# Masks of both layers in one landing space, feed-forward weights issued first, four units of codes loaded earlier, in a fused two-layer transformer kernel

### Which function is being tuned?

```python
h = _L0_tok_ref(L0_tok_log_dt, L0_tok_Lambda, x, 1024)       # state-space mixer: 256 rows a core
h = jnp.concatenate([h, txt], axis=1)                        # 154 text rows a core
h = h + _L0_attn_ref(_layernorm(h), L0_attn_weight, L0_attn_mask)
h = h + _L0_ffn_ref(_layernorm(h), ...)                      # quantised gate, up, down
h = h + _L1_attn_ref(_layernorm(h), L1_attn_mask, L1_attn_weight, L1_attn_bias)
h = h + _L1_ffn_ref(_layernorm(h), ...)                      # NF4 codes, absmax, rank-16 terms

# _L0_attn_ref, and _L1_attn_ref alike (1024 x 1024, blocks of 32 x 32)
block_mask = mask.reshape(nb, 32, kb, 32).astype(jnp.float32).sum(axis=(1, 3)) > 0
out = jnp.einsum('bsk,nk->bsn', data, weight * elem_mask)

# _L1_ffn_ref (H = 2752)
vals = NF4[codes] * jnp.repeat(absmax, 64)                   # for w_up and w_down
x2 = jax.nn.relu(x1 @ w_up + b_up + x1 @ w_up_lora_a @ w_up_lora_b)
y2 = x2 @ w_down + b_down + x2 @ w_down_lora_a @ w_down_lora_b
```

### Which lines change?

All sixteen mask chunks land in layer 1's weight space, the second eight each after the sum of the chunk eight before it. The three feed-forward weight loads no longer wait for the mask sums, and stand earlier in GpSimd's order. SyncE waits for the gate and up weights before it issues layer 1's masks; the down weights and the constants used late get semaphores of their own. The codes of units 4 to 7 are issued once layer 0 has projected, ahead of those of units 2 and 3. The table of orders is new (about half of it is shown).

```diff
-    "load_ffn": (403,),
+    "load_ffn": (368,),
-    "switch": (834,),
-    "mask_off": (840, 906, 929, 952, 974, 1006, 1074, 1112),
+    "switch": (920,),
+    "mask_off": (931, 952, 972, 992, 1013, 1078, 1098, 1119),
-    "moments0": (354, 418, 598, 805),
+    "moments0": (94, 176, 584, 719),
-    "smooth": (718, 862, 1029, 1184),
+    "smooth": (704, 875, 1034, 1185),
-    "gate_and_up": (999, 1138, 1210, 1342),
+    "gate_and_up": (1000, 1139, 1212, 1349),
-    "down_product": (1282, 1410, 1456, 1638),
+    "down_product": (1283, 1389, 1436, 1618),
-    "projection2": (1478, 1514, 1561, 1602, 1672, 1717, 1752, 1788, 1835, 1882, 1918, 1964, 2000),
+    "projection2": (1459, 1494, 1535, 1582, 1652, 1697, 1733, 1780, 1815, 1862, 1898, 1933, 1969),
-    "copy_rows3": (1883, 1976, 2048, 2108),
+    "copy_rows3": (1863, 2030, 2048, 2085),
...
         for u in range(AHEAD, AHEAD + READY):
             load_codes(u)
-        for u in range(AHEAD, AHEAD + 3):
-            if u < AHEAD + 2:
-                nc.sync.wait_ge(limited[-1], u - 1)
-            else:
-                nc.sync.wait_ge(unpacked, AHEAD)
-            load_absmax(u)
+
+    def load_ready_absmax():
+
+        for n, (count, arrived) in enumerate(((AHEAD - 1, limited[-1]), (AHEAD, limited[-1]), (AHEAD, unpacked))):
+            nc.sync.wait_ge(arrived, count)
+            load_absmax(AHEAD + n)
...
     def load_mask(k):
 
+        if k >= KC:
+            nc.sync.wait_ge(summed, k - KC + 1)
         nc.sync.dma_start(masks[k], io[f"am{k // KC}"][k % KC]).then_inc(mask_loaded[k], 16)
...
-        mask_space = [hs[:, t] for t in range(TXT_TILES, TILES)] + [xsg[:], xsu[:]]
-        mask_space += [w_gu.rearrange("p a k n -> p (a k n)").bitcast(F32)[:, D * i:D * (i + 1)] for i in range(4)]
-        mask_space += [w_attn[1][:, k] for k in range(KC)]
+        mask_space = 2 * [w_attn[1][:, k] for k in range(KC)]
...
             load_constants(smooth_consts, (ig, "ig"), (iu, "iu"))
-            load_constants(consts, (sg, "sg"), (su, "su"), (ii, "ii"), (sd, "sd"), (bias, "ab1"))
+            load_constants(inner_consts, (sg, "sg"), (su, "su"), (ii, "ii"))
+            sp.wait_ge(ffn_loaded, 16 * 2)
             for k in range(KC, 2 * KC):
                 prep["load_mask"](k)
             for k in range(KC, 2 * KC):
                 prep["load_weight"](k)
+            load_constants(consts, (sd, "sd"), (bias, "ab1"))
             sp.wait_ge(mix["k_taken"], TOK_ROWS // P)
             sp.wait_ge(prep["spread"], 2 * KC)
-            for u in range(AHEAD):
-                unpack["load"](u)
+            for u in range(2):
+                unpack["load_codes"](u)
+            unpack["load_absmax"](0)
             load_lora()
             sp.wait_ge(proj_done[0], TILES)
             unpack["load_ready"]()
+            for u in range(AHEAD):
+                if u >= 2:
+                    unpack["load_codes"](u)
+                if u >= 1:
+                    unpack["load_absmax"](u)
+            unpack["load_ready_absmax"]()
...
             def load_ffn(t, q, i):
 
-                pool.wait_ge(prep["summed"], KC)
                 G.dma_start(wg, io["wg"].rearrange("(k p) n -> p k n", p=P)).then_inc(ffn_loaded, 16)
                 G.dma_start(wu, io["wu"].rearrange("(k p) n -> p k n", p=P)).then_inc(ffn_loaded, 16)
-                G.dma_start(wd[:], io["wd"].rearrange("(k p) n -> p k n", p=P)).then_inc(ffn_loaded, 16)
+                G.dma_start(wd[:], io["wd"].rearrange("(k p) n -> p k n", p=P)).then_inc(down_loaded, 16)
```

More of the change, by code:

```diff
@@ L129 @@
     "empty_left": (0,),
[L130 to L138, removed]
@@ L152 @@
-    "moments1": (670, 730, 968, 1137),
-    "inverse_root1": (691, 763, 996, 1158),
-    "normalise_ffn": (704, 780, 1008, 1170),
-    "smooth": (718, 862, 1029, 1184),
-    "amax_and_scales": (764, 918, 1074, 1229),
-    "to_integers": (811, 955, 1112, 1266),
-    "switch": (834,),
-    "mask_off": (840, 906, 929, 952, 974, 1006, 1074, 1112),
-    "turn_quantised": (915, 1040, 1178, 1313),
-    "copy_turned": (954, 1056, 1195, 1326),
-    "gate_and_up": (999, 1138, 1210, 1342),
-    "scale_gate_up": (1040, 1180, 1281, 1388),
@@ L164 @@
[L164 to L171, removed]
-    "down_product": (1282, 1410, 1456, 1638),
-    "scale_down": (1311, 1433, 1512, 1677),
-    "add_ffn": (1336, 1460, 1527, 1691),
@@ L175 @@
[L175 to L180, removed]
-    "projection2": (1478, 1514, 1561, 1602, 1672, 1717, 1752, 1788, 1835, 1882, 1918, 1964, 2000),
[L182 to L195, removed]
-    "copy_rows3": (1883, 1976, 2048, 2108),
+    "mixer": (54, 115, 148, 222, 262, 312, 356, 452),
@@ new lines @@
+    "sum_mask": (94, 126, 253, 282, 295, 308, 417, 430, 677, 718, 734, 751, 777, 790, 803, 874),
+    "moments0": (94, 176, 584, 719),
+    "spread_sum": (107, 139, 266, 321, 325, 328, 443, 446, 703, 731, 747, 887, 891, 894, 898, 901),
+    "sum_blocks": (112, 144, 270, 326, 331, 396, 480, 486, 906),
+    "inverse_root0": (116, 198, 606, 749),
+    "normalise0": (143, 269, 617, 764),
+    "position_turns": (156,),
+    "turn_rows0": (157, 283, 642, 886),
+    "mask_first": (196, 210, 298, 382, 396, 408, 530, 543),
@@ new lines @@
+    "copy_rows0": (218, 450, 655, 905),
+    "block_sines": (229,),
+    "position_sines": (332,),
+    "position_exps": (352,),
+    "load_ffn": (368,),
+    "projection0": (410, 445, 572, 607, 698, 744, 779, 814, 850, 917, 965, 1053, 1089),
+    "block_factors": (422,),
+    "right_factors": (428,),
+    "mixer_half": (531, 658),
+    "take_tables": (532,),
+    "take_rows": (572, 707),
+    "add_projection0": (644, 744, 886, 1125),
+    "moments1": (656, 798, 900, 1138),
+    "inverse_root1": (678, 820, 921, 1160),
@@ new lines @@
+    "normalise_ffn": (690, 861, 932, 1171),
+    "smooth": (704, 875, 1034, 1185),
+    "amax_and_scales": (762, 925, 1079, 1230),
+    "to_integers": (816, 966, 1116, 1268),
+    "switch": (920,),
+    "mask_off": (931, 952, 972, 992, 1013, 1078, 1098, 1119),
+    "turn_quantised": (952, 1041, 1180, 1314),
+    "copy_turned": (966, 1057, 1196, 1328),
+    "gate_and_up": (1000, 1139, 1212, 1349),
+    "scale_gate_up": (1042, 1181, 1282, 1397),
+    "silu": (1058, 1197, 1313, 1423),
+    "gate_times_up": (1140, 1229, 1321, 1434),
@@ new lines @@
+    "clip": (1159, 1267, 1342, 1449),
+    "smooth_inter": (1170, 1278, 1361, 1473),
+    "amax_inter": (1211, 1298, 1382, 1488),
+    "to_integers_inter": (1226, 1320, 1407, 1512),
+    "turn_inter": (1252, 1343, 1424, 1530),
+    "copy_turned_inter": (1277, 1353, 1430, 1543),
+    "down_product": (1283, 1389, 1436, 1618),
+    "scale_down": (1312, 1413, 1474, 1642),
+    "add_ffn": (1335, 1448, 1489, 1656),
+    "moments2": (1362, 1502, 1523, 1694),
+    "inverse_root2": (1383, 1524, 1544, 1716),
@@ new lines @@
+    "normalise2": (1394, 1535, 1583, 1727),
+    "add_bias": (1408, 1554, 1597, 1760),
+    "turn_rows2": (1412, 1571, 1640, 1768),
+    "copy_rows2": (1430, 1620, 1653, 1781),
+    "projection2": (1459, 1494, 1535, 1582, 1652, 1697, 1733, 1780, 1815, 1862, 1898, 1933, 1969),
+    "bend0": (1500, 1548, 1817, 1887),
+    "limit0": (1548, 1568, 1830, 1905),
+    "bend1": (1569, 1596, 1850, 1925),
+    "limit1": (1587, 1609, 1865, 1944),
+    "bend2": (1608, 1631, 1899, 1964),
+    "add_projection2": (1629, 1734, 1852, 2005),
@@ L197 @@
+    "limit2": (1655, 1675, 1924, 1983),
+    "bend3": (1676, 1695, 1945, 2003),
+    "limit3": (1715, 1752, 1963, 2039),
+    "times_absmax": (1735, 1803, 1984, 2059),
+    "moments3": (1771, 1792, 1884, 2018),
+    "inverse_root3": (1793, 1827, 1906, 2040),
+    "normalise3": (1804, 1874, 2017, 2059),
+    "turn_rows3": (1851, 2004, 2035, 2073),
+    "copy_rows3": (1863, 2030, 2048, 2085),
 }
@@ L350, in weights @@
         return slots[u % len(slots)]
-    return dict(pool=pool, own_group=pool[:, 8 * D:8 * D + 32], slots=slots, spare=ahead_work + spare, spare_space=pool[:, 2 * D:6 * D], ahead_in=ahead_in, beside_in=beside_in, beside_work=beside_work, load=load, load_codes=load_codes, load_absmax=load_absmax, load_ready=load_ready,
+    return dict(pool=pool, own_group=pool[:, 8 * D:8 * D + 32], slots=slots, spare=ahead_work + spare, spare_space=pool[:, 2 * D:6 * D], ahead_in=ahead_in, beside_in=beside_in, beside_work=beside_work, load=load, load_codes=load_codes, load_absmax=load_absmax, load_ready=load_ready, load_ready_absmax=load_ready_absmax,
                 bend=[bend(i) for i in range(STAGES)], limit=[limit(i) for i in range(STAGES)], times_absmax=times_absmax,
@@ L684, in layers @@
         pO = [pb(f"pO{i}", [P, 2, HALF]) for i in range(2)]
-        tables, tables_ready, consts, smooth_consts, ffn_loaded, pow_const, txt_loaded = (sem(n) for n in ("tables_loaded", "tables_ready", "consts_loaded", "smooth_consts_loaded", "ffn_loaded", "pow_const", "txt_loaded"))
```

(13 more changed lines are left out.)

### What does the profiler show before the change?

One profiled execution on the slowest core, in us unless ns is written; L12 is line 12 of the kernel. 1 busy time (PEld: TensorE's weight loads), 2 busy tenths in 40 slices (PEclk: granted clock), 3 DMA queues, 4 the chain that ended last, 5 costly groups with the idle time before them and its releaser, 6 DMA issues.

```text
span 503.5 us, 4879 instructions; the slowest of 8 cores (495.0 to 503.5 us)
## 1 busy us (share of the span) xinstructions
PE 418.8 (83%) x1686; PEld 217.9 (43%) x1686; DVE 329.9 (66%) x454; ACT 300.5 (60%) x366; POOL 191.8 (38%) x128
## 2 busy tenths in 40 slices
PE   0114998947769999675799999999999999999996
PEld 0003654513334545332355555554545555555553
DVE  4499645046789895706389989798897996820000
ACT  0797179035355627527399989796997996720000
POOL 3003023099657584310315545353553553421000
PEclk9999999979889999968699999999999999999999
DMA  6999999910000022499919999768596998000000
GB/s 145 324 338 211 262 232 258 238 58 2 1 1 0 1 78 90 88 247 214 228 56 215 243 243 211 209 184 223 161 225 182 221 218 183 17 4 15 17 17 17
DMA packets 25673, 73.95 MB, mean 147 GB/s; under 512 B 4192, under 2 KB 7648, under 8 KB 25584
## 3 DMA queue, kind: packets, MB, share of 16 engines
q1 hardware_dynamic: 23040, 70.50, 54.3%
q0 software_dynamic: 2608, 3.15, 4.5%
HBM read 75.10 MB, written 1.68 MB: 152 GB/s over the span
## 4 chain that ended last, share of the span: by engine, by line
PE 54%; DVE 11%; DMA 11%; ACT 9%; POOL 7%; issue 4%; SPq 2%; POOLq 0%; DVEq 0%; ACTq 0%
PE nf_acc L1296 23%; PE nf_acc L1342 20%; DMA w_attn<-in_aw 4%; PE ly_pO L1081 3%; DMA w_attn<-in_codes 3%; DVE nf_work L324 3%; ACT nf_work L310 2%; POOL w_attn L415 2%; PE ly_pO L1102 2%; DVE w_attn L324 2%; DMA hs<-in_am 2%; POOL w_attn L345 1%; PE nf_acc L1310 1%; DMA un_pool<-in_codes 1%; PE nf_acc L1318 1%
## 5 line engine op out<-in xcount | busy, mean ns | idle before, releaser
L324 DVE SCALAR_TENSOR_TENSOR nf_work<-nf_codes,nf_work 128x1024 f32<-128x1024 int32 (+1 forms) x114 | 126.7, 1167 | 17.9 <-ACT nf_work L310 17.8
L310 ACT ACTIVATE nf_work<-nf_work,offs 128x1024 f32<-128x1024 f32 (+1 forms) x126 | 128.5, 1058 | 3.0 <-DVE nf_work L324 2.2
L1296 PE MATMUL nf_acc<-w_gu,w_attn 128*128 128x410 f32 x240 | 88.6, 522 | 3.4 <-ACT nf_x L1242 3.4
L345 POOL TENSOR_TENSOR w_attn<-w_attn,un_pool 128x1024 f32<-128x1024 f32 x18 | 42.4, 2355 | 75.0 <-DVE w_attn L324 74.6
L1342 PE MATMUL nf_acc<-nf_x,w_attn 128*128 128x410 f32 x176 | 61.7, 508 | 1.2 <-ACT nf_o L1249 1.2
L1296 PEld LDWEIGHTS nf_acc<-w_gu,w_attn 128*128 128x128 f32 x240 | 45.2, 193 | 40.5 <-issue 36.6
L1342 PE MATMUL nf_acc<-nf_x,un_pool 128*128 128x410 f32 x176 | 62.0, 508 | 0.0
L1085 PE MATMUL ly_pO<-w_attn,ly_xnt 128*128 128x512 f32 x128 | 56.6, 595 | 0.3 <-ACT ly_xnt L910 0.3
L1342 PEld LDWEIGHTS nf_acc<-nf_x,w_attn 128*128 128x128 f32 x176 | 33.0, 189 | 27.7 <-issue 25.6
L1342 PEld LDWEIGHTS nf_acc<-nf_x,un_pool 128*128 128x128 f32 x176 | 32.9, 190 | 26.3 <-issue 25.6
L969 POOL TENSOR_TENSOR ly_mv<-ly_mv,ly_mhalf 128x1 f32<-128x1 f32 x16 | 13.5, 842 | 76.5 <-DVE ly_mv L788 76.5
(11 more groups left out here) (194 smaller groups left out, 595.9 us busy)
## 6 DMA issues: line engine op xcount, KB each, us to landing
nf_codes<-in_codes SPq DMA_DIRECT2D x30, 512.0 KB, 6.4
un_pool<-in_absmax SPq DMA_DIRECT2D x50, 256.0 KB, 5.4
w_attn<-in_aw SPq DMA_DIRECT2D x16, 512.0 KB, 14.8
nf_absmax<-in_absmax SPq DMA_DIRECT2D x26, 256.0 KB, 5.3
w_attn<-in_am SPq DMA_DIRECT2D x8, 512.0 KB, 27.0
nf_codes<-in_codes SPq DMA_DIRECT2D x8, 384.0 KB, 4.5
w_gu<-in_am SPq DMA_DIRECT2D x4, 512.0 KB, 20.0
un_pool<-in_codes SPq DMA_DIRECT2D x4, 512.0 KB, 13.0
```

The costliest lines, as they stand in the source:

```text
L310: nc.scalar.activation(work[:, 0:n], (codes if i == 0 else work)[:, 0:n], ACT.Prelu, scale=scale, bias=offs[:, i:i + 1], alpha=leak).then_ ...
L324: nc.vector.scalar_tensor_tensor(out=(slots[u % len(slots)] if last else work)[:, 0:n], in0=codes[:, 0:n], scalar=offset, in1=work[:, 0:n] ...
L345: nc.gpsimd.tensor_tensor(top, top, absmax[:, 0:n], ALU.mult).then_inc(unpacked, 1)
L1296: mm(y, w[:, k * P:(k + 1) * P], xt[:, k], start=(k == 0), stop=False)
```

### How long did it take before?

| what | us |
|---|---|
| three executions, median (lowest to highest) | 526.71 (505.11 to 533.26) |
| the profiled execution | 505.25 |
| its span on the slowest core (core 7) | 503.5 |
| TensorE busy, of the span | 418.8 (83%) |
| VectorE busy | 329.9 (66%) |
| ScalarE busy | 300.5 (60%) |
| GpSimd busy | 191.8 (38%) |

### What did the forecast say?

The prediction took TensorE to bound the kernel from about 250 us, so the end moves with when its products get going. Sum: 505.25 - 8.2 - 1.9 - 2.2 = 492.9 us, predicted as 493 us, between 484 and 504.

### Faster or slower?

Change in run time: -3.9%.

The changed kernel took 485.56 us (median of five executions, 484.81 to 508.79) and the kernel before 506.58 us (five executions, 504.91 to 533.26). Some executions of every kernel here but one ran with a lower granted clock on one or both dies; the ratios leave them out, and of the profiled execution with the new order alone, which was such a one, only the four undisturbed cores are read. The ratio is 0.961, with a 95% interval of 0.959 to 0.964, which is 19.6 us of 505. The profiled execution took 485.56 us, with 483.8 us on its slowest core (core 3).

The account below looks back on a forecast made before the run.

Parts of the forecast that it names:

- ScalarE's wait for codes: Start of the second stage: ScalarE waits for the codes of unit 4; issuing them early takes 8.2 us off the path.
- slow products after it: Start of the second stage: TensorE's next sixteen products take 7.69 us instead of 5.78; about 1.9 us to be saved.
- 2.2 us in the first stage: First stage: masking behind more of the feed-forward on GpSimd saves a quarter of TensorE's 8.76 us idle time, 2.2 us.
- has slack before its projection: First stage: what layer 1's masks lose by waiting has slack before layer 1's projection; no time counted for it.
- with hardly any pause: Start of the second stage: with early codes TensorE hardly pauses, so about 1.9 us of slow products go as well.
- The way to the other side: First stage: early feed-forward weights share full DMA engines, layer 0's projection starts some 12 us later; time about 507 us.

### Why was the prediction right on the direction and the range, and wrong on where the time lay?

It forecast 493 us (484 to 504): 505.25 less 8.2 us of ScalarE's wait for codes, 1.9 us of slow products after it, and 2.2 us in the first stage. The kernel took 485.56 us, in the range but 7 us below the sum. That it was this near is partly luck, as two errors went against each other: the first stage was undervalued by some 10 us, the codes were overvalued by about 3.

**The main cause, which was under-sized.** Layer 1's weight masking sits in GpSimd's queue, where it waits for weights from DMA, and in the kernel before the feed-forward's smoothing of the second tile sat behind it. So the end of the first stage hung on the moment at which those weights were there. The prediction saw this order, but valued it at a quarter of the TensorE idle time of a single 25 us stretch, 2.2 us. The first stage became 12.5 us shorter (first product of the second stage at 206.6 us, from 219.1 us, medians of eight cores). Read at TensorE's second gate product, which came 12.6 us earlier, it has two parts:

- *The order, 8.1 us.* With the old order (the kernel before, the same with the codes issued early, and all new loads with the old order) TensorE's second gate product began 26.8 to 26.9 us after the first masking on all 24 cores, even where that had slid from 93.0 to 105.7 us. With the new order it began 18.7 to 18.8 us after it, on all eight cores of the changed kernel. Putting a single masking back ahead of a single smoothing in the changed kernel brought the distance to 25.6 to 25.9 us on seven cores and 23.7 us on the eighth. The second stage started 5.9 us later, and the time rose by 7.8 us (ratio 0.977 against 0.961, some 2 us either way). So most of the 8.1 us is GpSimd's order. The rest wasn't tried apart; one candidate is on VectorE, where a clipping of 2 us no longer stands ahead of the add that the gate product waits for.
- *The loads, 4.5 us.* The first masking began at 94.9 us instead of 99.4 us. With the old order kept and all loads changed it began at 95.5 us, and the second stage 4.5 us earlier. The prediction said that what layer 1's masks lose by waiting "has slack before its projection". The projection did have slack; but the masking was on the path long before it, through GpSimd's queue. Here the weights came earlier, not later. Which of the load edits did this wasn't tried apart. The feed-forward's down weights had landed by 70.5 us and no longer at 105.2 us (core 3), so they weren't in flight beside layer 1's weights; that this is the reason isn't shown.

An idle share couldn't tell this: the delay of one queue shifted everything behind it, most of it beyond the stretch that was counted.

**The codes: right mechanism, one size too large.** The prediction took 8.2 us for ScalarE's wait and 1.9 us for the slowly restarted products, 10.1 us in all. With the early codes alone the ratio was 0.990, 5.2 us with 3 us either way. By the medians they saved 4.4 us from the first product of the second stage to its second full group of sixteen, and 2.5 us from there to the end, where the slow products lie: 6.9 us. Taken out of the changed kernel they cost 7.3 us by the medians. So the 8.2 us was the term that was too large. It was one core's wait: the eight cores before show 1.8 to 8.2 us, with a median of 4.5 us, and the one that was read was the longest. That TensorE would then run with hardly any pause was right: 15.0 to 15.2 us from the first product to the second full group on every core, where it had been 16.8 to 23.1 us.

**The way to the other side didn't come.** Early feed-forward weights were to delay layer 0's projection by 12 us. With all loads changed and the old order, it started at 48.5 us (48.9 us before, medians); in the changed kernel at 43.1 us. The new order alone brought it to about 44 us as well, so the order is what moved it.

Sum, from the medians: 8.1 + 4.5 + 4.4 + 2.5 = 19.5 us, and the ratio says 19.6 us. So close an agreement is chance, since the span of the median core of the kernel before alone moves by over 2 us from one execution to the next. The first stage gave 12.5 us of it, where the prediction expected 2.2 of 12.3.

The measured times of the parts don't add up as well. The new order alone, with the loads as before, took 5.0 us off (ratio 0.990), and all new loads with the old order 10.2 us (0.980): 15.2 of 19.6 us. On top of the new loads the order is worth 9.3 us, and 8.0 us at the start of the second stage. Where the order loses some 4 us without the new loads stays open. One guess was that the first gate product then waits for the down weights, by up to 5.5 us. Removing that wait brought it from 103.7 to 98.8 us, and the second, at 117.3 and 117.4 us, not at all (medians). With the order alone, the wait had held the second gate product on two of the four cores that are read, by 2 and 3 us; but the masking also began 0.8 us later in the run without the wait, which blurs the comparison.

### What carries over to other kernels?

Where an engine's static queue holds a task that waits for a transfer, look at what stands behind it, not at the engine's busy share: here one masking ahead of one smoothing cost 6 to 8 us, on an engine busy for 38% of the span. To find such a tie, compare the cores of one execution: if two events keep a fixed distance on all of them while both slide, one path leads from the first to the second, or both hang on a third. Then move the first alone and see whether the second follows. And read a wait on all cores before it goes into a sum; here the slowest core had the longest, 8.2 us against a median of 4.5.

### What did the runs show of the hardware?

**Transfers of two issuing engines at once.** The two later feed-forward weights took this long to land, in us, on core 3 of the kernel before (issued at 45.1 and 45.9 us).

```profile
w_gu<-in_wu POOLq DMA_DIRECT2D x1, 1024.0 KB, 48.5
ly_wd<-in_wd POOLq DMA_DIRECT2D x1, 1024.0 KB, 59.3
```

The same two in the changed kernel, issued at 24.6 and 25.4 us.

```profile
w_gu<-in_wu POOLq DMA_DIRECT2D x1, 1024.0 KB, 40.0
ly_wd<-in_wd POOLq DMA_DIRECT2D x1, 1024.0 KB, 45.1
```

The down weights landed at 105.2 and at 70.5 us. The Trainium skill (DMA: Bandwidth & Descriptors, Issuing engines are not separate DMA queues) says that transfers of all issuing engines run on the same 16 DMA engines and interleave; 1 MB that needs 59.3 us beside SyncE's loads agrees. What I hadn't expected is the rate. The stretches of core 3 of the kernel before, the first without and the second with GpSimd's transfers in flight (the last figure is GB/s, the one before it the DMA share):

```profile
20.00:40.00 20.00, 1.91 (x6) 1.50 (x6) 18.28 (x56) 19.88 (x48) 0.00 (x0) 1.00 0.99 322
...
80.00:95.00 15.00, 14.69 (x57) 7.50 (x55) 3.80 (x11) 8.47 (x10) 0.74 (x2) 1.00 1.06 251
```

And of the changed kernel, the first with them and the second without:

```profile
40.00:60.00 20.00, 17.98 (x160) 10.35 (x161) 18.36 (x28) 9.25 (x25) 0.75 (x2) 1.00 1.01 199
...
80.00:95.00 15.00, 14.23 (x41) 6.75 (x40) 6.90 (x18) 12.19 (x20) 6.20 (x7) 1.00 0.97 316
```

At the same full share the core moves 322 and 316 GB/s without them, 251 and 199 GB/s with them. The cause wasn't isolated; other loads differ between the stretches as well.

**The granted clock after a short pause.** On core 3 of the kernel before, TensorE stood idle for 1.66 us and, 0.63 us of work later, for 3.80 us. The granted clock was then 0.50 of full speed from 238 to 243 us, which is 1.2 GHz, and the group of sixteen products that began at 238.49 us took 8.27 us. From 248 to 258 us, with TensorE busy throughout, it was 1.00, which is 2.4 GHz, and such groups took 5.78 us (the number before the last two is the clock):

```profile
238.00:243.00 5.00, 4.51 (x7) 2.46 (x8) 1.78 (x2) 0.83 (x2) 2.34 (x1) 0.50 1.01 243
248.00:258.00 10.00, 10.00 (x30) 5.23 (x29) 8.46 (x7) 9.58 (x9) 1.02 (x1) 1.00 0.08 25
```

On core 3 of the changed kernel, with 1.69 us of idle before the group, the clock was 0.50 from 226 to 228 us and the group took 7.45 us; on the seven other cores, with 0.57 to 1.58 us, it took 5.75 us. The length of the pause alone doesn't decide it: with one masking put back in the changed kernel, core 3 had 1.67 us of idle before the same group, and it took 5.75 us. With the codes issued late in the changed kernel (core 2, 4.19 and 3.43 us idle) it took 8.39 us. The Trainium skill (TensorE: Matmul & The Clock Gate, Part 1) says that the array falls to 1.2 GHz when idle and runs at 2.4 GHz when busy; these rows agree with it in direction.
